# Two 512-step scans of a unit joined into one scan of 1024 steps

**Trace summary.** How to read it: one execution, slowest core, us unless ns; L and a number is a source line. 1 busy time by engine, 2 the same in 40 slices (tenths; PEclk the granted TensorE clock), 3 DMA queues, 4 the chain that set the end, 5 groups by cost and what they waited for, 6 DMA issues and landing times.

```text
span 5490.3 us, 60717 instructions
## 1 busy us (share of the span) xinstructions
PE 3994.0 (73%) x14592; PEld 2225.6 (41%) x14592; DVE 4580.5 (83%) x4782; ACT 2837.6 (52%) x6114; POOL 3675.8 (67%) x2189
## 2 busy tenths in 40 slices
PE   3437868687686877868677686877868677686877
PEld 0114435344353434435344353434435344353545
DVE  4999888888988889888888988889888898888950
ACT  4555555455654555555555554545555465555421
POOL 4767767676776767767676766667767676776631
PEclk6668989889898988989899898988989889898989
DMA  4554546565464654545565465554555555465644
GB/s 129 171 155 141 173 147 180 156 186 169 126 175 154 184 168 145 171 149 173 162 182 169 130 173 158 176 173 148 160 155 178 160 175 171 129 182 157 186 126 144
DMA packets 435277, 885.28 MB, mean 161 GB/s; under 512 B 89968, under 2 KB 91248, under 8 KB 434864
## 3 DMA queue, kind: packets, MB, share of 16 engines
q1 hardware_dynamic: 434864, 880.67, 53.5%
HBM read 784.90 MB, written 95.42 MB: 160 GB/s over the span
## 4 chain that ended last, share of the span: by engine, by line
DVE 30%; PE 29%; issue 14%; POOL 10%; DMA 8%; ACT 5%; SPq 3%; DVEq 1%; ACTq 0%; POOLq 0%
PE misc L478 25%; DVE dA L930 15%; DVE states L940 9%; DMA down_w<-dn_scratch 6%; POOL states L822 5%; PE y L478 3%; DVE misc L980 2%; ACT dA L633 2%; SPq L408 1%; DMA gate_up_w<-gu_scratch 1%; ACT tmp L656 1%; POOL tmp L834 1%; SPq L389 1%; ACT xn L717 1%; DVE hid L962 1%
## 5 line engine op out<-in xcount | busy, mean ns | idle before, releaser
L822 POOL TENSOR_TENSOR states<-dd_rep,b_rep 128x1024 f32<-128x1024 f32 x1024 | 2412.6, 2372 | 775.4 <-PE y L478 575.9
L930 DVE TENSOR_TENSOR_SCAN dA<-dA,carry,states 128x512 f32<-128x512 f32 x2048 | 2597.6, 1277 | 194.7 <-ACT dA L633 163.0
L633 ACT ACTIVATE dA<-dd_rep,a_neg 128x512 f32<-128x512 f32 x2048 | 1332.2, 684 | 1411.8 <-DVE states L940 1388.2
L478 PE MATMUL misc<-xnT,gate_up_w 128*128 128x256 f32 x6144 | 1620.2, 425 | 462.5 <-DVE hid L962 323.0
L478 PEld LDWEIGHTS misc<-xnT,gate_up_w 128*128 128x128 f32 x6144 | 1297.8, 215 | 896.3 <-DVE hid L962 358.8
L940 DVE TENSOR_TENSOR states<-dA,c_rep 128x1024 f32<-128x1024 f32 x1024 | 1232.1, 1203 | 0.2 <-ACT carry L618 0.2
L478 PE MATMUL y<-states,fold 128*32 128x512 f32 x4096 | 645.9, 743 | 723.7 <-DVE states L940 661.7
L478 PE MATMUL misc<-down_w,hid 128*128 128x512 f32 x1536 | 737.6, 628 | 164.2 <-DMA down_w<-dn_scratch 164.0
L849 POOL TENSOR_TENSOR hid<-hid,up_f 128x256 f32<-128x256 f32 x384 | 278.8, 726 | 488.4 <-DVE hid L962 486.8
L478 PEld LDWEIGHTS y<-states,fold 128*32 128x32 f32 x4096 | 123.6, 124 | 1092.5 <-issue 687.1
L478 PE MATMUL misc<-x_in,in_w 128*128 128x512 f32 x1024 | 515.5, 641 | 56.0 <-DMA x_in<-xT_dram 28.1
(11 more groups left out here) (58 smaller groups left out, 3020.0 us busy)
## 6 DMA issues: line engine op xcount, KB each, us to landing
dd_rep<-dd_scratch SPq DMA_DIRECT2D x4096, 64.0 KB, 2.2
gate_up_w<-gu_scratch SPq DMA_DIRECT2D x384, 512.0 KB, 3.9
down_w<-dn_scratch SPq DMA_DIRECT2D x192, 1024.0 KB, 6.6
dd_scratch<-dd SPq DMA_DIRECT2D x128, 512.0 KB, 4.5
b_rep<-bc_scratch SPq DMA_DIRECT2D x256, 128.0 KB, 2.8
c_rep<-bc_scratch SPq DMA_DIRECT2D x256, 128.0 KB, 3.6
x_in<-xT_dram SPq DMA_DIRECT2D x32, 512.0 KB, 6.3
res<-x_dram SPq DMA_DIRECT2D x16, 1024.0 KB, 5.4
```

The costliest lines, as they stand in the source:

```text
L478: return nc.tensor.matmul(out_, lhsT, rhs, start=(k == 0), stop=(k == n - 1), skip_group_check=True)
L633: nc.scalar.activation(dA[:, k % 2, j, :], dd_rep[:, r, 0, :], ACT.Exp, scale=a_neg[:, hh, BLK * b + r, 2 * p + j:2 * p + j + 1]).then_inc ...
L822: nc.gpsimd.tensor_tensor(states[:, k % SLOTS, :, :], dd_rep[:, r, 1, :].unsqueeze(1).broadcast_to([P, 2, T]), b_rep[:, 2 * p:2 * p + 2, : ...
L930: last = nc.vector.tensor_tensor_scan(dA[:, k % 2, j, :], dA[:, k % 2, j, :], states[:, k % SLOTS, j, :], carry[:, hh, BLK * b + r, n1:n1 ...
```

**Old kernel.**

| what | before |
|---|---|
| time, median of 3 runs | 5488.73 us (5482.49 to 5492.86) |
| the profiled execution: its time, its span | 5492.11 us, 5490.3 us |
| VectorE (DVE) busy | 4580.5 us, 83% |
| TensorE (PE) busy | 3994.0 us, 73% |
| GpSimd (POOL) busy | 3675.8 us, 67% |
| ScalarE (ACT) busy | 2837.6 us, 52% |
| chain that ended last, by engine | DVE 30%, PE 29%, issue 14%, POOL 10%, DMA 8%, ACT 5% |

**Reference program.**

```python
delta = softplus(dt @ dt_w.T + dt_b)
A = -exp(A_log)
dA = exp(delta[..., None] * A)                       # (batch, time, channel, state)
dBu = delta[..., None] * Bm[:, :, None, :] * xc[..., None]

def step(h, inp):
    dA_t, dBu_t, C_t = inp
    h = h * dA_t + dBu_t
    return (h, einsum('bds,bs->bd', h, C_t))
_, ys = scan(step, h0, (dA, dBu, C))
y = ys + xc * Dp
y = y * silu(z)
# then the output projection; x = layernorm(x + mamba(x))
# x = layernorm(x + down(silu(gate(x)) * up(x)))
```

**Modification.** A unit's two tiles are scanned by one instruction over 1024 steps. To make the second tile begin from its own carry, ScalarE changes the first column of that tile after the exponentials: it adds dA times the carry to the first column of dBu, and then sets that column of dA to zero. VectorE multiplies by C right behind the scan of the same unit, and waits for that scan. ScalarE saves a unit's last states, for the next chunk, two ticks later than it did, ahead of the exponentials that overwrite them.

```diff
-            def save_carry(u, q, k):
-
-                i = u * UNITS + k
-                act.wait_ge(s_scan, i + 1)
+            def save_carry(q, k):
+
                 b, p, r = k // 8, k // 4 % 2, k % 4
                 nc.scalar.copy(carry[:, q, BLK * b + r, 2 * p:2 * p + 2], dA[:, k % 2, :, T - 1]).then_inc(s_carry, 1)
...
                     if not (early(c, 1) and hh == 0 and k < 2):
                         act.wait_ge(s_prod, i - 1)
+                        save_carry(*((hh, k - 2) if k >= 2 else (qn, k - 2 + UNITS)))
+                        act.wait_ge(s_carry, i - 1)
                     for j in range(2):
                         nc.scalar.activation(dA[:, k % 2, j, :], dd_rep[:, r, 0, :], ACT.Exp,
                                              scale=a_neg[:, hh, BLK * b + r, 2 * p + j:2 * p + j + 1]).then_inc(s_dA, 1)
+                    first = dA[:, k % 2, 1, 0:1]
+                    act.wait_ge(s_dA, 2 * i + 2)
+                    act.wait_ge(s_dbu, i + 1)
+                    nc.scalar.activation(states[:, k % SLOTS, 1, 0:1], first, ACT.Identity,
+                                         bias=states[:, k % SLOTS, 1, 0:1],
+                                         scale=carry[:, hh, BLK * b + r, 2 * p + 1:2 * p + 2]).then_inc(s_first, 1)
+                    act.wait_ge(s_first, i + 1)
+                    nc.scalar.copy(first, zero[:, :]).then_inc(s_joint, 1)
...
                     if "scan" in parts:
                         exps(k)
-                    if k == 0 and "fin" in parts:
-                        save_carry(u - 1, qn, UNITS - 1)
-                    if k > 0 and "scan" in parts:
-                        save_carry(u, hh, k - 1)
...
-                def scan(k, j):
+                def scan(k):
+
 
                     i = u * UNITS + k
                     b, p, r = k // 8, k // 4 % 2, k % 4
-                    dve.wait_ge(s_dA, 2 * i + j + 1)
-                    if j == 0:
-                        dve.wait_ge(s_dbu, i + 1)
-                    n1 = 2 * p + j
-                    last = nc.vector.tensor_tensor_scan(dA[:, k % 2, j, :], dA[:, k % 2, j, :], states[:, k % SLOTS, j, :],
-                                                        carry[:, hh, BLK * b + r, n1:n1 + 1], ALU.mult, ALU.add)
-                    if j == 1:
-                        last.then_inc(s_scan, 1)
+                    dve.wait_ge(s_joint, i + 1)
+                    nc.vector.tensor_tensor_scan(dA[:, k % 2, :, :].rearrange("p j t -> p (j t)"),
+                                                 dA[:, k % 2, :, :].rearrange("p j t -> p (j t)"),
+                                                 states[:, k % SLOTS, :, :].rearrange("p j t -> p (j t)"),
+                                                 carry[:, hh, BLK * b + r, 2 * p:2 * p + 1], ALU.mult, ALU.add
+                                                 ).then_inc(s_scan, 1)
...
-                    dve.wait_ge(s_carry, uu * UNITS + k + 1)
+                    dve.wait_ge(s_scan, uu * UNITS + k + 1)
...
                     if "scan" in parts:
-                        scan(k, 0)
-                    if k == 0 and "fin" in parts:
-                        times_c(u - 1, UNITS - 1)
-                    if k > 0 and "scan" in parts:
-                        times_c(u, k - 1)
-                    if "scan" in parts:
-                        scan(k, 1)
+                        scan(k)
+                        times_c(u, k)
```

More of the change, by code:

```diff
@@ L225, in mamba_pair_ffn_kernel @@
         eps_c = sb("eps_c", [P, TB])
+        zero = sb("zero", [P, 1])
         pacer = sb("pacer", [P, 1])
@@ L258, in mamba_pair_ffn_kernel @@
         s_skip = sem("y_with_skip_ready")
+        s_xh = sem("xh_ready")
+        s_first = sem("second_tile_begun")
+        s_joint = sem("tiles_joined")
         s_carry = sem("carry_saved")
-        s_xh = sem("xh_ready")
         s_halo = sem("halo_saved")
@@ L610, in _ @@
             act.wait_ge(s_prep, 1)
-            act.wait_ge(s_zero, 5 + NF)
-            def save_carry(u, q, k):
-                i = u * UNITS + k
-                act.wait_ge(s_scan, i + 1)
+            act.wait_ge(s_zero, 6 + NF)
+            def save_carry(q, k):
                 b, p, r = k // 8, k // 4 % 2, k % 4
@@ L791, in _ @@
             nc.gpsimd.memset(eps_c[:, :], EPS).then_inc(s_zero, 1)
+            nc.gpsimd.memset(zero[:, :], 0.0).then_inc(s_zero, 1)
             for k, (a, _) in enumerate(LOG1P_FACTORS):
@@ L794, in _ @@
                 nc.gpsimd.memset(sq_bias[:, k:k + 1], root * a).then_inc(s_zero, 1)
-            pool.wait_ge(s_zero, 5 + NF)
+            pool.wait_ge(s_zero, 6 + NF)
             def rstd_steps(which, cc):
@@ L890, in _ @@
             nc.vector.tensor_scalar(a_neg[:, :, :, :], a_neg[:, :, :, :], -1.0, None, ALU.mult).then_inc(s_prep, 1)
-            dve.wait_ge(s_zero, 5 + NF)
+            dve.wait_ge(s_zero, 6 + NF)
             def norm_stats(which, cc):
```

**Predicted.** VectorE, busy for 83% of the span, was taken to bound most ticks. Scans +30 us, waits for the join +50 us and earlier products -60 us summed to +20 us: 5510 us, range 5420 to 5600 us.

**Outcome.** New time over old: 1.0140, so slower.

The changed kernel takes 5562.47 us (median of 4 runs, 5548.0 to 5575.17) against 5488.43 us for the kernel before in the same runs: a ratio of 1.0140, 95% interval 1.0122 to 1.0159, 74 us slower. The profiled execution has a span of 5566.0 us.

What follows compares the result with a forecast made beforehand.

Steps and rivals of the forecast that it cites:

- The direction: Whole kernel: slower, chance 0.48, against faster 0.35 and within 0.2% 0.17.
- the sum: Whole kernel: scan cost, join waits and earlier products together give +20 us, 5510 us.
- VectorE's scans: VectorE: the pair of scans costs 20 to 90 us over 1024 units, perhaps half on the path: +30 us.
- its waits for the join: VectorE after late gates: scan waits for both exponentials and the join, 110 us in all, half absorbed by TensorE: +50 us.
- products that come earlier: TensorE: products come about 1.2 us earlier, shortening its 158 waits: 60 us gained of a possible 190 us.
- ScalarE has room on average: ScalarE: at 52% busy it has room on average for the two small added instructions.
- The size of the instructions: ScalarE: two small instructions, with a bias and a wait, take about 0.5 us a unit.
- The wait behind a late gate: VectorE, 84 late gates: next scan waits for both exponentials and the join, some 1.3 us more, 110 us in all.
- The pair of scans: VectorE: scan start to product start takes 2.38 to 2.45 us instead of 2.36, 0.02 to 0.09 us more a unit.
- The fixed part of a scan: VectorE: 0.14 to 0.21 us of a scan is fixed, so 1024 steps last 2.34 to 2.41 us.
- The forecast's rival: Shorter TensorE waits shrink VectorE's stalls, ScalarE's lead hides the join: gain 150 us, time 5420 us; faster given 0.35.

Runs made afterwards that it cites:

- the join's first waits: New order with two 512-step scans and no join, plus only ScalarE's waits for its own exponentials and GpSimd's dBu: 5485.45 us, ratio 0.9995 to the kernel before.
- one wait each: New order, two scans, two spare-column ScalarE instructions a unit, plus ScalarE's wait for dBu: 5545.34 us; or plus the second scan's wait for the second instruction: 5538.53 us.

**Why the prediction was right or wrong.**

The direction was right, though it had been given only 0.48, and 5562 us lies in the range of 5420 to 5600 us. But the sum was +20 us and the kernel lost 74 us. The sum's terms were +30 us for VectorE's scans, +50 us for its waits for the join, and -60 us for products that come earlier. ScalarE's own lateness stood in it at nothing, and it cost 69 us. The other three terms, +20 us together, came to 0 us for the new order and about 8 us for the one scan that waits for the join (ratio 1.0125 to 1.0140). That their sum is so close is partly luck, as each of them turned out otherwise than forecast.

**The main cause is the join: two one-column instructions of ScalarE for each of 1024 units.** With one scan of 1024 steps and without them (the second tile then runs on from the first one's end) the kernel took 5467.05 us, a ratio of 0.9978 to the kernel before; with them 1.0140. With two scans of 512 steps in the new order (below: the new order alone) it was 0.9999 without and 1.0125 with them (the join beside two scans). So the join costs 69 to 89 us, and the rest of the change at worst nothing. Put on spare columns where nobody waits for them, two such instructions still cost 37 us; with the waits of the join around them, but still on spare columns, the whole loss was there (1.0135). TensorE's clock does not explain it: the mean granted clock (1 is full speed) was 0.859 in the changed kernel, against 0.868 before, but also 0.859 in the kernel that had only the join's first waits and took 5485.45 us.

**That ScalarE has room on average, at 52% busy, is the step that failed.** The size of the instructions was forecast well: 0.5 us a unit, against 0.352 us and 0.163 us. What they cost was mis-sized, at 50 us, as if only VectorE's waits for the join were paid. ScalarE's instructions stand in one stream, and its lateness goes out to engines that do not wait for the join at all: 37 us where nobody waits for the two instructions, 69 us beside two scans. With the join beside two scans, where no wait of VectorE for the join shows, the sync queue waited longer for ScalarE's exponentials before it could issue the loads of delta. The waits of the sync queue: first the kernel with the new order alone, then with the join beside two scans, then with two instructions on spare columns that nobody waits for.

```profile
SPq L411 <- ACT dA L636: 536.4, 261, 13.8
```

```profile
SPq L411 <- ACT dA L636: 638.1, 324, 12.3
```

```profile
SPq L412 <- ACT dA L637: 630.7, 310, 12.5
```

The last two are nearly alike, so these waits go with the first 37 us of the loss and do not tell the rest apart.

The weights of the feed-forward part are issued by the same queue behind those loads. The timeline at the turn of the halves in one chunk, first with the order alone:

```profile
2486.31 1.30 ACT L636 ACTIVATE dA<-dd_rep,a_neg 128x512 f32<-128x512 f32 x2
...
2489.53 1.70 SPq L392 DMA_DIRECT2D b_rep<-bc_scratch  x4
...
2507.36 1.23 DVE L944 TENSOR_TENSOR states<-dA,c_rep 128x1024 f32<-128x1024 f32 x1
...
2509.02 0.34 SPq L356 DMA_DIRECT2D gate_up_w<-gu_scratch  x1
...
2512.07 5.38 PE L481 MATMUL misc<-xnT,gate_up_w 128*128 128x256 f32 x16 [3.35 <-DMA gate_up_w<-gu_scratch]
...
2517.82 0.39 ACT L736 ACTIVATE hid<-misc 128x256 f32<-128x256 f32 x1
...
2518.24 0.42 DVE L966 SCALAR_TENSOR_TENSOR hid<-hid,misc 128x256 f32<-128x256 f32 x1 [1.67 <-ACT hid L736]
2518.30 1.30 ACT L636 ACTIVATE dA<-dd_rep,a_neg 128x512 f32<-128x512 f32 x2
2519.11 2.47 DVE L934 TENSOR_TENSOR_SCAN dA<-dA,carry,states 128x512 f32<-128x512 f32 x2 [0.45 <-ACT dA L636]
```

and the same place with the join beside two scans:

```profile
2511.65 1.30 ACT L636 ACTIVATE dA<-dd_rep,a_neg 128x512 f32<-128x512 f32 x2
...
2514.87 1.69 SPq L392 DMA_DIRECT2D b_rep<-bc_scratch  x4
...
2531.79 1.23 DVE L952 TENSOR_TENSOR states<-dA,c_rep 128x1024 f32<-128x1024 f32 x1
...
2534.49 0.39 SPq L356 DMA_DIRECT2D gate_up_w<-gu_scratch  x1
...
2537.08 5.38 PE L481 MATMUL misc<-xnT,gate_up_w 128*128 128x256 f32 x16 [3.92 <-DMA gate_up_w<-gu_scratch]
...
2543.26 0.42 DVE L974 SCALAR_TENSOR_TENSOR hid<-hid,misc 128x256 f32<-128x256 f32 x1 [2.24 <-ACT hid L744]
```

Count from the product in each (2507.36 and 2531.79). The exponentials that the delta loads wait for start 21.05 us before it with the order alone and 20.14 us before it with the join: ScalarE is 0.91 us late. The next loads that the queue issues after that (L392) are late by the same, 17.83 against 16.92 us before the product. Some 20 us on the queue has not made it up: the gate's weights are issued 1.66 us after the product and, with the join, 2.70 us after it. TensorE starts on them at 4.71 and 5.29 us, and VectorE's wait for that gate grows by 0.57 us, from 1.67 to 2.24 us.

This chunk is one of the few in which VectorE waits there at all with the new order alone. Over 13 chunks the load was issued 1.87 us after that product on average with the new order alone and 2.73 us with the join beside two scans, and VectorE waited for the gate in 2 and in 11 of them (9 with the spare columns, all 13 in the changed kernel). Its mean wait there went from 0.25 to 1.50 us, most of the 1.68 us by which this tick grew with the join beside two scans. So a load that had come just in time came too late. Another 1.15 us a chunk went in ticks 30 to 31 of the second half, where the down projection waits for its weights; that place is told of below. That the sync queue carries the loss was read from traces and not tried by a run with another order of the loads.

**The wait behind a late gate was seen in the right place and costs what was forecast each time.** The same place in the changed kernel:

```profile
2553.07 0.39 ACT L744 ACTIVATE hid<-misc 128x256 f32<-128x256 f32 x1
...
2553.49 0.42 DVE L969 SCALAR_TENSOR_TENSOR hid<-hid,misc 128x256 f32<-128x256 f32 x1 [1.95 <-ACT hid L744]
2553.54 1.30 ACT L636 ACTIVATE dA<-dd_rep,a_neg 128x512 f32<-128x512 f32 x2
...
2554.95 0.35 ACT L641 ACTIVATE states<-dA,states,carry 128x1 f32<-128x1 f32 x1
2555.34 0.16 ACT L645 COPY dA<-zero 128x1 f32<-128x1 f32 x1
2555.53 2.36 DVE L936 TENSOR_TENSOR_SCAN dA<-dA,carry,states 128x1024 f32<-128x1024 f32 x1 [1.63 <-ACT dA L645]
```

From the start of ScalarE's tanh to the scan's start it is 2.46 us here (2553.07 to 2555.53) and 1.29 us without a join and with two scans (2517.82 to 2519.11): 1.17 us more, where 1.3 us had been forecast. This is why the tick at the second half's beginning is 3.41 us longer than with the new order alone, double what the join costs there beside two scans (1.68 us). At the three places in a chunk where a late gate comes before the scan, and at the first half's beginning, the change loses 6.75 us a chunk against the join beside two scans, some 108 us in 16 chunks (worked out from one trace of each); 110 us had been forecast, from 84 late gates, of which half was to be absorbed by TensorE. It is the cheaper scan that takes most of it back: in the ticks in which VectorE runs without a break the change is 4.6 us a chunk faster.

**The pair of scans was sized right for each unit; the 30 us made from it did not show.** Forecast were 0.02 to 0.09 us more a unit for the pair of scans; the trace shows 2.38 us against 2.36 us. The fixed part of a scan comes out as 0.20 us (twice 1.277 less 2.352), inside the 0.14 to 0.21 us that had been assumed. That was luck in part: the two rows it was said to come from, a scan of 1.277 us at twice the time for a column of an operation of 0.67 us, give 0.06 us if both have the same fixed part. And the product that starts 2.36 us after two scans in a row was not free of both, as the forecast had it: it belongs to the first of them, which had ended about 1.1 us before. Against two scans with a product right behind them (2.49 us from the first scan's start to the product's, in the run with the new order alone) the merged scan saves 0.11 us a unit, some 110 us of VectorE's work in all. Of that only 0.0021, 11 us, reached the time when the merged scan was tried without a join, because the scan then waits for both exponentials at each restart; the intervals of these two ratios (0.9964 to 0.9991 and 0.9986 to 1.0011) just overlap. The Trainium skill, in "DVE: opcode table, instruction layouts, handler registers and perf-mode slots", section 6 ("Datapath and trigger behaviour"), says that the built-in scan runs at half throughput. The trace agrees: 512 more steps took 1.075 us more (2.352 less 1.277), 2.10 ns a step, while for the operations of lines 987 and 969 a column costs 1.07 ns (0.689 us for 512, 0.415 us for 256).

**The 60 us that earlier products should bring did not reach the time.** TensorE's waits for products fell from 661.7 to 199.9 us, but its waits for the y that VectorE takes out of PSUM came up, 335.9 us, and those for the banks that VectorE's gate product frees went from 332.7 us to 515.3 us:

```profile
PE misc L478 <- DVE hid L962: 332.7, 108, 4.8
```

Before, the first and the third made 994.4 us and the second was too short for the list of the longest waits; after, the three make 1051.1 us. With the new order alone they look the same and the time is that of the kernel before, 5480.59 against 5481.92 us. There was a gain all the same, on VectorE: in that run it stood idle for 92 us less than before (817.8 against 909.8 us), above all ahead of the down projection's sums (226.4 against 324.5 us) and of the gates (183.4 against 244.0 us). But the order that brought it made the product wait for its own scans: from the first scan's start to the product's it takes 2.49 us instead of 2.36 us, and VectorE was busy for 82 us more (4663.0 against 4580.5 us). The two cancel.

The forecast's rival, that the kernel would end 70 us faster as ScalarE's longer lead hides the join, did not come true even with nothing to hide: with the new order and one scan, but without the join, the kernel gained 0.0022, 12 us. That VectorE's stalls would shrink with the new order, as that rival had it, was right.

**What to carry to other kernels.**

An engine at 52% busy time can still cost time: here two small instructions that nobody waited for cost 37 us. What stands behind them in the engine's stream comes later for everyone who waits for it: count who that is, the queue that issues loads included, before giving the engine fix-up instructions. When a change merges two instructions, price the fix-up by itself: here the merge was worth at best 11 us and its two tiny instructions cost 69 to 89 us. A wait that a reordering removes is a gain only after what the reordering costs is taken off: here 92 us of VectorE's idle time went and 82 us of busy time came.

**What was not expected of the hardware.**

A one-column instruction of ScalarE is not small: 0.352 us with a scale and a bias from SBUF, half of the 0.682 us of an exponential over 512 columns, and 0.163 us for the copy. The Trainium skill, "ScalarE: Activation LUTs", section "Rules for kernel authors", gives about 0.3 us for an instruction whose bias is an operand of 128 x 1, and 0.83 ns an element on top. The trace comes near: the instruction with a scale and a bias took 0.352 us for one column, and the rows of line 667 (0.798 us for 512 columns with both operands) and line 641 (0.352 us for one) differ by 0.446 us, 0.87 ns a column.

The load of the down projection's weights that is issued in tick 28 of the second half takes between 6 and 11 us to land. In the kernel with the join beside two scans, in one chunk:

```profile
2682.93 0.38 SPq L366 DMA_DIRECT2D down_w<-dn_scratch  x1
...
2693.87 5.39 PE L481 MATMUL misc<-down_w,hid 128*128 128x512 f32 x8 [3.52 <-DMA down_w<-dn_scratch]
...
2699.30 0.69 DVE L917 TENSOR_TENSOR xn<-misc,xn 128x512 f32<-128x512 f32 x1 [6.56 <-PE misc L481]
```

and in the next chunk of the same execution:

```profile
3017.39 0.38 SPq L366 DMA_DIRECT2D down_w<-dn_scratch  x1
...
3021.18 7.03 PE L481 MATMUL misc<-down_w,hid 128*128 128x512 f32 x16
...
3028.25 0.69 DVE L917 TENSOR_TENSOR xn<-misc,xn 128x512 f32<-128x512 f32 x1 [1.08 <-PE misc L481]
```

Issued at the same place of the tick, the load landed 10.8 us after its issue in one, and TensorE could start only then (2693.87). In the other it landed 6.1 us after, before TensorE needed it, and VectorE waited 1.08 us instead of 6.56 us. Of 13 chunks the tick in which VectorE waits here, tick 30, was over 8 us long in 8 with the join beside two scans, in 6 in the changed kernel, in 3 with the new order alone, and in 1 with two instructions on spare columns that nobody waits for. With the join's waits put around those it was so in 7 and 8 (one wait each) and in 10 (both). But it was so in 5 as well when nobody waited for them and they stood in 10 of the 32 ticks only, so the long loads do not need the waits of the join. What makes the load take longer was not settled. It matters for the 32 us that lie between two instructions that nobody waits for and the join beside two scans: in one trace of each, ticks 30 and 31 are 1.9 of the 2.1 us a chunk.
